# Row maxima of attention scores in 64x64 TensorE tiles instead of 64x128 tiles, with new orders of steps on every engine

## The chip, the cores and the metric

The kernel runs on one core of a Trainium2 chip. The metric is device time in microseconds (us) from the start to the end of one execution; smaller is better. TensorE (PE in the profile) multiplies matrices into eight PSUM banks of 128 partitions by 512 floats; VectorE (DVE), ScalarE (ACT) and GpSimd (POOL) do the elementwise work, and SyncE (SP) issues DMAs.

## The reference, cut to what matters

A layer norm feeds two branches, causal attention (16 query heads, 4 key heads, head size 16, two sequences of 1024 tokens) and a mixture of 8 experts of which each token uses 2. Their sum is added to the input.

```python
xn = _layernorm(x)
q, k = apply_rope(q, cos, sin), apply_rope(k, cos, sin)     # 16 and 4 heads of 16
attn = jnp.einsum('bhqd,bhkd->bhqk', q, k) / np.sqrt(HD)
attn = jnp.where(mask[None, None], -jnp.inf, attn)          # causal
attn = jax.nn.softmax(attn, axis=-1)                        # needs the maximum of each row
out = jnp.einsum('bhqk,bhkd->bhqd', attn, v) ... @ wo
x = x + out + experts(xn)                                   # top 2 of 8, silu(x1) * x3, w2
```

## The kernel before, in words

Attention is cut into 16 jobs (line 55): a sequence, one of its two chunks of 512 queries, and one of four groups of four heads that share a key head. A job first computes the maximum of every row of scores (steps `maxima`, letter m), then turns the maxima into two extra rows of the stacked queries (`rows`, M; `rows_turned`, t; `rows_placed`, u), so that the scores that are computed a second time (`scores`, s) come out with the maximum already subtracted. ScalarE takes their exponential, GpSimd masks the diagonal blocks, and `product` (v) multiplies the weights with the values.

A query or key with its high and low parts takes 64 partitions, so two heads lie one above the other in `QS`, and a score matmul uses 64 of TensorE's 128 rows. The profile writes this as `64*128`: 64 rows by 128 columns. Two such matmuls, one in each half of the rows, write two different banks. The products are `128*32`: four matmuls side by side in the columns, one for each head. Projections, transposes and experts are `128*128`.

A `maxima` step fills two banks with 512 keys each for the two heads of a pair and 128 queries on the partitions (lines 768 to 794), and VectorE reduces all 1024 columns in one instruction (L671). `FILLS` says which blocks of 128 queries by 128 keys make up a step. In a step on the diagonal, L784 first writes the mask into both banks (four matmuls of 256 columns), and L792 adds eight matmuls of 128 columns. A job in a first chunk takes 5 steps, in a second chunk 13, in all 144.

The order of the work on each engine is a string of letters (`ORDER`, line 113), one letter a step, and `BANKS` gives the banks of each TensorE step in that order. Every engine runs its string in order and waits for semaphores. Before its string GpSimd sets up masks and constants (lines 368 to 391).

Of the kernel before, what the change touches and what calls it, by code (L numbers as in the profile page):

```python
# [59 lines left out]

SPOTS = 8
HEAD_SPOTS = QT * SPOTS
FILLS = [[
    ([(0, 0, 1), (1, 1, 1), (2, 2, 1), (3, 3, 1)], True, (0, 16, 8)),
    ([(2, 0, 2), (3, 0, 2)], False, (17, 8, 1)),
    ([(1, 0, 1), (3, 2, 1)], False, (9, PILE * HEAD_SPOTS, 18)),
], [
    ([(4, 4, 1), (5, 5, 1), (6, 6, 1), (7, 7, 1)], True, (32, 16, 8)),
    ([(4, 0, 4)], False, (36, 2, 1)),
    ([(5, 0, 4)], False, (44, 2, 1)),  # L70
    ([(6, 0, 4)], False, (52, 2, 1)),
    ([(6, 4, 2), (7, 4, 2)], False, (49, 8, 1)),
    ([(7, 0, 4)], False, (60, 2, 1)),
    ([(5, 4, 1), (7, 6, 1)], False, (41, PILE * HEAD_SPOTS, 18)),
]]


def maxima_of(chunk):
    steps = []
    for blocks, diagonal, (first, apart, step) in FILLS[chunk]:  # L80
        each = [[(pair, *block) for block in blocks] for pair in range(PAIRS_OF_HEADS)]
        if apart == PILE * HEAD_SPOTS:
            steps.append((sum(each, []), diagonal, (first, apart, step)))
        else:
            steps += [(parts, diagonal, (first + PILE * HEAD_SPOTS * pair, apart, step)) for pair, parts in enumerate(each)]
    return steps


MAXIMA = [(o, f, *fill) for o, (_, c, _) in enumerate(JOBS) for f, fill in enumerate(maxima_of(c))]
# [9 lines left out]
def ends(product):  # L99
# [15 lines left out]
        "pxPxjjxxjxxjjxjjmmxmmjxmmxJxmJmxmmxJmmJxmmssJmsmsmsxJmmsJxmsssmsmsssmsssmsssmsvmsmssvssmssvmmJsmssms"  # L115
        "vmsssmvmsssmsvsmsrmsssmvssmsvmsssvmsssmrsssrmsmvssmsvssmssvmssmvssmvmssmsvsmssvmmsssvssmssmvmssmsssm"
        "sssmvmssmssvsmsmssvmsssvmsmssrmssvmsmssvsmssmsssssvsssvsssssmvvssmvssmrssrsmssmsmssvmssvmsmssvssmsms"
        "ssvmssmvmsmssvssmsmsvsmssvmsmssvmsmssvmssvmssmsssmssrssmvmssvmsssrvmssssvssssmsvvemssreasmsssaEssmss"
        "ssEremsssvmssvmsmsvvssmeEmsssvmsssvmserEysmmssareymssymssmssEavmssmsvssmEaysmsmeymssvvssmssvmssvmsss"
        "mvssmeaEmssvmsseearyssmssvssssmvEEssmssvsmssvssmssvmsemssssvmsmeEvsmssvmssEeassvvssssssEyeassssvvsss"  # L120
        "sEysssssseyassssvvssssarvvsssssseEyssssvvvvrErEayaaayayyyy"),
    ACT=(
        "xxNNNzljxlzxxjNjzjlxlNNxNjNzljjxzzxzlzxxjJzzJxlJzxzJlxssJslssxJsxssssJsssssssssslsssssssvJsssssslsss"
        "sssvssssssslsssvssssssslssssssvsssssssssssssssssslssssssssvsssssssssssssssslssssssssssssssssssvsssss"
        "ssssslssssssssssssGsssvsssssssssssssssssssvssssssssssssssvsssssssssvesseassssassssssesssssssvssessss"
        "sssevssseassssssasssssassessssssssssssvsessaseeasssssssssssssssssssssessssvsesssssesassssssesassssss"
        "ssssssssessavssssssasssssssssesvaaaaa"),
# [17 lines left out]
    "76-547653642765402705472076527064276046702654075427104613504275407425743072453704265-65046-246703246"  # L145
    "706324-063246-30623756076524-0654-265407635206376502-65246-05427650-26504-6254-05432-430264-06342630"
    "2653-0652746705274-0754-270547254-05247-5074275410-754-7534207-653-2605432604354032-463-06254-650426"
    "54-0652407532-730257-3072-57210-57032-573-073542704327643076-47610-476210765413--7463216537062570376"
    "5201736520365-1754-7430264310-2610-461362703657265074365403257627405-742517405274075--75210-473-0754"
    "2-75047352101765473276413-76541-7653174-5173-67154-63514376-1736572043-43210354--65432106546320--654"  # L150
    "3216543210654321-4765320--7653210767532----754321765473657")
# [31 lines left out]
def build(nc, x, w_proj, wo, w1, w3, w2, tables, out):  # L183
    ctx = ExitStack()
    with ctx:
        def sb(name, shape, dt=F32):
            return ctx.enter_context(nc.sbuf_tensor(name, shape, dt))
# [19 lines left out]
        MASKS = sb("MASKS", [P, ROWS + 2 * P], BF16)  # L207
        HIDE = MASKS[:, 0:ROWS]
        SHOW_TO = [MASKS[:, ROWS + a * P:ROWS + (a + 1) * P] for a in range(2)]
# [15 lines left out]
        PM = sb("PM", [P, 2, GRP, QT, SPOTS])  # L225
        PM2 = sb("PM2", [P, GRP, CQ, SPOTS // 4])
# [65 lines left out]
        def bank(step, at=0):  # L292
            return ps[:, places[step][at][0], :]
# [23 lines left out]
        def _(sp):  # L317
# [4 lines left out]
            sp.wait_ge(ruled, 7)  # L322
            sp.dma_start(MASKS[ROWS:P], MASKS[0:ROWS]).then_inc(halved, 16)

            for kind, n in steps_of("SP"):
# [14 lines left out]
                elif kind == "rows_placed":  # L340
# [3 lines left out]
                    for h in range(PILE):  # L344
                        for part in range(2):
                            row = h * ROWS + 3 * HD + part
                            pairs = slice(grp * PAIRS_OF_HEADS, (grp + 1) * PAIRS_OF_HEADS)
                            tokens = slice(b * SEQ + c * CHUNK, b * SEQ + (c + 1) * CHUNK)
                            sp.dma_start(QS[row:row + 1, pairs, tokens],
                                         MT[2 * (PILE * h + part):2 * (PILE * h + part) + 2, n % 2].rearrange("a i n -> a (i n)")).then_inc(m_rows[n % 2], 16)  # L350
# [14 lines left out]
        def _(pool):  # L365
# [9 lines left out]
            upper, last = slice(0, ROWS), ROWS - 2  # L375
            for t, op, first, fill in ((HIDE, ALU.is_ge, 0, -BIG), (SHOW_TO[0], ALU.not_equal, 0, 1.0),
                                       (SHOW_TO[1], ALU.not_equal, ROWS, 1.0)):
                g.affine_select(out=t[upper], in_=t[upper], compare_op=op, fill=fill, base=first,
                                pattern=[[-1, t.shape[1]]], channel_multiplier=1).then_inc(ruled, 1)
            pool.wait_ge(ruled, 3)  # L380
            for t, fill in ((HIDE, -BIG), (SHOW_TO[0], 0.0), (SHOW_TO[1][:, 0:ROWS], 1.0), (SHOW_TO[1][:, ROWS:P], 0.0)):
                g.affine_select(out=t[upper], in_=t[upper], compare_op=ALU.is_ge, fill=fill, base=last,
                                pattern=[[0, t.shape[1]]], channel_multiplier=-1).then_inc(ruled, 1)
# [9 lines left out]
            for kind, n in steps_of("POOL"):  # L393
# [50 lines left out]
                elif kind == "rows":  # L444
# [4 lines left out]
                    rows = MX[:, n % 2].rearrange("p i a h -> p i h a")  # L449
                    for h in range(PILE):  # L450
                        part = g.tensor_copy(MP[:, n % 2, :, h, 0, :], rows[:, :, h, :])  # L451
# [3 lines left out]
                    for h in range(PILE):  # L455
                        part = g.tensor_tensor(MP[:, n % 2, :, h, 1, :], rows[:, :, h, :], MP[:, n % 2, :, h, 0, :], ALU.subtract)
# [128 lines left out]
        def _(dve):  # L585
# [22 lines left out]
            for kind, n in steps_of("DVE"):  # L608
# [50 lines left out]
                elif kind == "maxima":  # L659
                    o, f, _, _, (first, apart, step_) = MAXIMA[n]  # L660
# [8 lines left out]
                    row = PM[:, grp % 2, 0]  # L669
                    spots = bass.AP(row.tensor, row.offset + first, [row.ap[0], [HEAD_SPOTS, PILE], [apart, 2], [step_, 2]])  # L670
                    v_.tensor_reduce(spots, two_banks(step).rearrange("p h (a s n) -> p h a s n", a=2, n=P), AX.X, ALU.max  # L671
                                     ).then_inc(m_max, 1)
                elif kind == "rows":
                    _, c, grp = JOBS[n]
                    tiles = slice(c * CQ, (c + 1) * CQ)

                    dve.wait_ge(m_max, M_DONE[n])

                    after(dve, m_parts, n - 1)
                    v_.tensor_reduce(MX[:, n % 2].rearrange("p i a (h o) -> p (a h) i o", o=1), PM[:, grp % 2, :, tiles, 0:(c + 1) * CQ],  # L680
                                     AX.X, ALU.max).then_inc(m_row, 1)
# [218 lines left out]
```

## Time and profile before

| | us |
|---|---|
| median of three runs (272.1 to 272.5) | 272.4 |
| span of the profiled execution, first to last instruction | 269.7 |
| left around that span, if the profiled execution took the median | 2.7 |
| TensorE busy | 248.7 (92%) |
| VectorE busy | 224.5 (83%) |
| ScalarE busy | 216.3 (80%) |
| GpSimd busy | 125.9 (47%) |

An engine's busy time is the time in which an instruction of it is under way. TensorE's matmuls overlap, and the recorded end of one lies well after the moment at which the next may start, so its rate is read from starts and not from durations. The granted clock is full speed in all forty slices of the page.

### The profile page before, as it was taken

To read this page: it belongs to the slowest core of one execution; us is meant where nothing else is said; L and a number is where in the kernel's file an instruction comes from. 1 tells how busy PE (TensorE), PEld (TensorE's weight loads), DVE (VectorE), ACT (ScalarE), POOL (GpSimd) and SP (SyncE) were. 2 spreads that over 40 slices of the span, in tenths; PEclk is the share of its full clock that TensorE was granted. 3 is DMA by queue.
4 is the path that set the end of the run, shared out by engine and by line. 5 is a ranking of instruction groups with operands and counts; after the bars stand their busy time and mean duration, and the time that the engine had idled before them with its cause. 6 is when DMAs were issued, how large, how long until landed. Compare 5 with 4: busy or idle time off the path is not lost.

```text
span 269.7 us, 6324 instructions
## 1 busy us (share of the span) xinstructions
PE 248.7 (92%) x2312; PEld 115.3 (43%) x2325; DVE 224.5 (83%) x312; ACT 216.3 (80%) x518; POOL 125.9 (47%) x260
## 2 busy tenths in 40 slices
PE   5675899999999999998999998999999999999996
PEld 5342556533444242334443344346433522444384
DVE  3843899999999999999999999999999889722152
ACT  1699889897998798998887889884758798899821
POOL 8575557497899441073330854624204333424130
PEclk9999999999999999999999999999999999999999
DMA  7627062432124101202125501101110320232114
GB/s 233 202 62 160 17 136 62 100 77 64 22 60 102 38 4 23 60 19 63 22 50 152 154 6 22 40 19 22 22 21 2 79 52 11 58 108 71 23 41 134
DMA packets 49102, 17.62 MB, mean 65 GB/s; under 512 B 43120, under 2 KB 48560, under 8 KB 49072
## 3 DMA queue, kind: packets, MB, share of 16 engines
q1 hardware_dynamic: 48384, 16.43, 25.2%
q10 hardware_dynamic: 688, 0.79, 0.9%
q8 instruction: 18, 0.29, 0.4%
q14 instruction: 12, 0.10, 0.1%
HBM read 4.46 MB, written 2.10 MB: 24 GB/s over the span
## 4 chain that ended last, share of the span: by engine, by line
PE 63%; DVE 17%; ACT 9%; issue 6%; POOL 3%; POOLq 0%; ACTq 0%; DVEq 0%
PE ps L826 19%; PE ps L807 11%; DVE PM L671 10%; PE ps L792 9%; PE ps L766 6%; ACT PR L557 5%; PE ps L866 5%; PE ps L845 5%; PE ps L864 3%; PE ps L784 2%; PE ps L835 2%; PE ps L853 1%; PE ps L756 1%; DVE STAT L633 1%; DVE AO L695 1%
## 5 line engine op out<-in xcount | busy, mean ns | idle before, releaser
L557 ACT ACTIVATE PR<-ps 128x512 f32<-128x512 f32 (+1 forms) x320 | 155.6, 578 | 25.6 <-PE ps L807 24.2
L671 DVE TENSOR_REDUCE PM<-ps 128x8 f32<-128x1024 f32 x144 | 168.6, 1217 | 4.2 <-PE ps L792 3.5
L826 PE MATMUL ps<-PR,VA 128*32 128x512 f32 (+3 forms) x768 | 76.2, 494 | 0.6 <-ACT PR L557 0.4
L807 PE MATMUL ps<-STACKS 64*128 64x512 f16 (+3 forms) x384 | 68.3, 327 | 1.1 <-ACT PR L557 0.4
L465 POOL TENSOR_SCALAR_AFFINE_SELECT PR<-PR 128x512 f32<-128x512 f32 x64 | 39.7, 637 | 58.4 <-ACT PR L557 58.4
L792 PE MATMUL ps<-STACKS 64*128 64x128 f16 (+2 forms) x640 | 58.0, 261 | 1.8 <-DVE PM L671 1.5
L792 PEld LDWEIGHTS ps<-STACKS 64*128 64x128 f16 x640 | 25.8, 94 | 34.8 <-DVE PM L671 20.1
L807 PEld LDWEIGHTS ps<-STACKS 64*128 64x128 f16 x384 | 22.3, 93 | 38.8 <-ACT PR L557 20.8
L480 POOL TENSOR_TENSOR HB<-MIXED,GATE 128x512 bf16<-128x512 f32 x16 | 16.7, 1042 | 34.4 <-DVE MIXED L725 27.1
L826 PEld LDWEIGHTS ps<-PR,VA 128*32 128x32 f32 x768 | 17.9, 108 | 28.3 <-issue 23.8
L766 PE MATMUL ps<-WP,XT 128*128 128x392 f32 x64 | 24.7, 512 | 4.6 <-ACT XT L503 4.1
L845 PE MATMUL ps<-W,XNB 128*128 128x512 bf16 x51 | 15.3, 380 | 1.9 <-issue 1.3
L440 POOL TENSOR_TENSOR MIXED<-MIXED 128x256 f16<-128x256 f32 x16 | 10.8, 672 | 12.7 <-ACT MIXED L548 12.6
L866 PE MATMUL ps<-WO,AT 128*128 128x256 f32 x64 | 16.5, 380 | 0.0
L766 PEld LDWEIGHTS ps<-WP,XT 128*128 128x128 f32 x64 | 10.9, 189 | 12.4 <-ACT XT L503 5.5
L725 DVE TENSOR_TENSOR MIXED<-MIXED,ps 128x512 f32<-128x512 f32 x16 | 10.8, 678 | 6.1 <-PE ps L845 4.9
L784 PE MATMUL ps<-MASKS 64*128 64x256 bf16 x128 | 13.2, 272 | 1.9 <-issue 1.2
L718 DVE SCALAR_TENSOR_TENSOR MIXED<-MIXED,ps 128x512 f32<-128x512 f32 x16 | 10.7, 671 | 3.8 <-ACT MIXED L576 3.8
L451 POOL CAST MPW<-MX 128x8 f16<-128x8 f32 x32 | 5.2, 191 | 18.4 <-DVE MX L680 18.3
L729 DVE TENSOR_TENSOR X<-ps,X 128x256 f32<-128x256 f32 x16 | 6.7, 421 | 6.2 <-PE ps L866 6.2
L564 ACT COPY OA<-ps 128x512 f32<-128x512 f32 x16 | 9.6, 597 | 2.7 <-PE ps L826 2.6
L503 ACT COPY XT<-ps 128x256 f32<-128x256 f32 x16 | 6.1, 379 | 6.9 <-PE ps L756 6.9
(94 smaller groups left out, 249.7 us busy)
## 6 DMA issues: line engine op xcount, KB each, us to landing
X<-x SPq DMA_DIRECT2D x8, 256.0 KB, 6.4
out<-X SPq DMA_DIRECT2D x16, 128.0 KB, 1.8
MIXED<-w SPq DMA_DIRECT2D x3, 512.0 KB, 3.8
STACKS<-MT SPq DMA_DIRECT2D x64, 2.0 KB
WP<-w_proj ACTq DMA_DIRECT2D x1, 392.0 KB, 4.4
WO<-wo ACTq DMA_DIRECT2D x1, 256.0 KB, 6.2
STACKS<-MIXED SPq DMA_TRANSPOSE x16, 3.3
MT<-MPW SPq DMA_TRANSPOSE x16, 2.4
```

What stands on the lines that cost most here:

```text
L440: g.tensor_tensor(TS[:, n % 2, 0:QH, 2, :], heads[:, 0:QH], TS[:, n % 2, 0:QH, 0, :], ALU.subtract)
L465: mask = g.affine_select(out=blk, in_=blk, compare_op=ALU.is_ge, fill=0.0, base=0, pattern=[[0, GRP], [1, P]], channel_multiplier=-1)
L480: g.tensor_tensor(HB[:, n % 2].rearrange("p (e f) -> p e f", e=E), HG[:, n % 3].rearrange("p (e f) -> p e f", e=E), GATE[:, n, :].unsqueez ...
L557: a.activation(PR[:, k % RING, j, 0:width], bank(step)[:, 0:width], ACT.Exp, scale=scale_bits).then_inc(s_exp, 1)
L671: v_.tensor_reduce(spots, two_banks(step).rearrange("p h (a s n) -> p h a s n", a=2, n=P), AX.X, ALU.max).then_inc(m_max, 1)
L766: mm = t_.matmul(bank(step)[:, 0:PROJ], XT[:, tile % 2, k, :], WP[:, k, :], start=(k == 0), stop=(k == KT - 1))
L784: t_.matmul(keys, SHOW_TO[half][rows], HIDE[rows].unsqueeze(1).broadcast_to([ROWS, CQ, ROWS]), start=half == 0, stop=False, skip_group_che ...
L792: mm = t_.matmul(bank(step, h)[:, at * P:(at + n_kb) * P], lhs, rhs, start=not diagonal and at == 0, stop=at + n_kb == CQ, skip_group_chec ...
L807: mm = t_.matmul(bank(step)[:, at:at + width], KS[rows, grp, (b * QT + kb) * P:(b * QT + kb + 1) * P], QS[rows, grp * PAIRS_OF_HEADS + j / ...
L826: mm = t_.matmul(o_bank(o)[VW * j:VW * (j + 1), CHUNK - width:CHUNK], VA[:, b * KVH + grp, kb, :], PR[:, n % RING, j, at:at + width], star ...
L845: mm = t_.matmul(bank(step), XNB[:, k, n * P:(n + 1) * P], w[:, k, :], start=(k == 0), stop=(k == KT - 1))
L866: mm = t_.matmul(bank(step)[:, 0:D], AT[:, n % 2, k, :], WO[:, k, :], start=False, stop=(k == KT - 1))
```

## The change

A `maxima` step now takes 64 queries instead of 128. The two pairs of heads of the group lie side by side in TensorE's columns: the pair a writes partitions 64a to 64a+63, and the head h of the pair writes bank h. A step is then four matmuls, one in each 64x64 quarter of the array, for each piece of keys. A row of 64 queries against the 512 keys before its chunk fills one step (`BEFORE`); the diagonal parts of rows 0 to 6 of a chunk are shorter than 512 keys, and `shared` puts two of them into one step. Row 3's part, 256 keys, has a step of its own that is half as wide. There are still 5 and 13 steps a job, 144 in all. The mask is now the 64x64 triangle alone, on the blocks at which a row ends, and two masks less have to be made.

The maxima of a step go to other places of `PM`, the array that is turned (`MPW`) holds eight blocks of 128 columns instead of four, and the rows are placed by DMAs of two rows with pieces of 64. The strings of all engines and the table of banks are new. The lengths of the strings and the numbers of each kind of step are the same.

```diff
+HALF = P // 2
+ROWS_OF_CHUNK = 2 * CQ
 SPOTS = 8
-HEAD_SPOTS = QT * SPOTS
-FILLS = [[
-    ([(0, 0, 1), (1, 1, 1), (2, 2, 1), (3, 3, 1)], True, (0, 16, 8)),
-    ([(2, 0, 2), (3, 0, 2)], False, (17, 8, 1)),
...
+def region(row):
+    return 2 * row + 1 if row < CQ else 2 * (ROWS_OF_CHUNK - 1 - row)
+def shared(short, long):
+    return [(short, 0, short + 1), (long, 0, long + 1)], HALF, (region(long) * SPOTS - short - 1, 8)
+DIAGONALS = [
+    ([(3, 0, 4)], 4 * HALF, (region(3) * SPOTS, 1)),
+    shared(2, 4),
+    shared(1, 5),
+    shared(0, 6),
+    ([(7, 0, 8)], CHUNK, (region(7) * SPOTS, 1)),
+]
+BEFORE = [([(row, -8, 8)], CHUNK, ((region(row) * SPOTS + (3 if row < CQ or row == 7 else 7)), 1)) for row in range(ROWS_OF_CHUNK)]
+FILLS = [DIAGONALS, BEFORE + DIAGONALS]
+MAXIMA = [(o, f, *fill) for o, (_, c, _) in enumerate(JOBS) for f, fill in enumerate(FILLS[c])]
...
-        "pxPxjjxxjxxjjxjjmmxmmjxmmxJxmJmxmmxJmmJxmmssJmsmsmsxJmmsJxmsssmsmsssmsssmsssmsvmsmssvssmssvmmsJmssms"
+        "pxxjPjxxxjxxjjjjxmmmmmjmxxJxmmmJxmJmmmxJxmmssJxmmssJssmmxJmssmsssmsssssmsmsssmvmsssvsmssmssvmmsmJmsv"
...
-        MPW = sb("MPW", [P, 2, CQ, P], F16)
+        MPW = sb("MPW", [P, 2, ROWS_OF_CHUNK, P], F16)
...
-                    v_.tensor_reduce(spots, two_banks(step).rearrange("p h (a s n) -> p h a s n", a=2, n=P), AX.X, ALU.max
+                    maxima = PM[:, grp % 2, c].rearrange("p h r s -> p h (r s)")[:, :, first:first + spots]
+                    v_.tensor_reduce(maxima, two_banks(step)[:, :, 0:spots * wide_].rearrange("p h (s n) -> p h s n", n=wide_), AX.X, ALU.max
...
+                    quarters = [(h, a, slice(ROWS * h, ROWS * (h + 1)), slice(HALF * a, HALF * (a + 1)))
+                                for h in range(PILE) for a in range(PAIRS_OF_HEADS)]
...
+                        for h, a, rows, half in quarters:
+                            bank_ = bank(step, h)[half].rearrange("p (s k) -> p s k", k=HALF)
+                            hidden_ = bank_[:, ends_at[0] - 1:ends_at[-1]:max(ends_at[-1] - ends_at[0], 1)]
+                            t_.matmul(hidden_, SHOW[rows], HIDE[rows].unsqueeze(1).broadcast_to([ROWS, len(parts), ROWS]),
+                                      start=True, stop=False, skip_group_check=True)
+                    for (row, first, count), end in zip(parts, ends_at):
+                        tokens = b * SEQ + c * CHUNK + row * HALF
+                        keys = b * SEQ + c * CHUNK + first * HALF
+                        for h, a, rows, half in quarters:
+                            mm = t_.matmul(bank(step, h)[half, (end - count) * HALF:end * HALF],
+                                           QS[rows, grp * PAIRS_OF_HEADS + a, tokens:tokens + HALF],
+                                           KS[rows, grp, keys:keys + count * HALF],
+                                           start=not masked_ and end == count, stop=end == ends_at[-1], skip_group_check=True)
```

Three places show what this does to the rows of the engines. First TensorE in the middle of the program, among the steps of a second chunk, before (L792 is a `maxima` step, L807 `scores`, L826 `product`):

```order
L792 MATMUL ps<-STACKS 128x512 x2
L807 MATMUL ps<-STACKS 128x512 x2
L792 MATMUL ps<-STACKS 128x512 x2
L807 MATMUL ps<-STACKS 128x512
L826 MATMUL ps<-PR,VA 32x256 x4
L807 MATMUL ps<-STACKS 128x512
L792 MATMUL ps<-STACKS 128x512 x2
L807 MATMUL ps<-STACKS 128x512 x2
L826 MATMUL ps<-PR,VA 32x512 x4
```

The same kind of place in the changed kernel (L779 is `maxima`, L795 `scores`, L814 `product`):

```order
L779 MATMUL ps<-STACKS 64x512 x4
L795 MATMUL ps<-STACKS 128x512 x2
L814 MATMUL ps<-PR,VA 32x512 x4
L779 MATMUL ps<-STACKS 64x512 x4
L795 MATMUL ps<-STACKS 128x512 x2
L779 MATMUL ps<-STACKS 64x512 x4
L795 MATMUL ps<-STACKS 128x512
L814 MATMUL ps<-PR,VA 32x384 x4
L814 MATMUL ps<-PR,VA 32x128 x4
L795 MATMUL ps<-STACKS 128x512
L779 MATMUL ps<-STACKS 64x512 x4
```

Maxima and scores still alternate, but they are no longer of one shape: a `maxima` step has four matmuls on 64 partitions of output, its neighbours have one or two on 128.

Second, TensorE at a diagonal step, before (L784 writes the mask, L792 the scores below it):

```order
L784 MATMUL ps<-MASKS 128x4x64 x4
L792 MATMUL ps<-STACKS 128x128 x8
L807 MATMUL ps<-STACKS 128x512 x2
L826 MATMUL ps<-PR,VA 32x256 x4
L784 MATMUL ps<-MASKS 128x4x64 x4
L792 MATMUL ps<-STACKS 128x128 x8
```

And in the changed kernel (L773 writes the mask, L779 the scores, the short row ahead of the long one):

```order
L773 MATMUL ps<-MASKS 64x2x64 x4
L779 MATMUL ps<-STACKS 64x128 x4
L779 MATMUL ps<-STACKS 64x384 x4
L814 MATMUL ps<-PR,VA 32x512 x4
L773 MATMUL ps<-MASKS 64x2x64 x4
L779 MATMUL ps<-STACKS 64x64 x4
L779 MATMUL ps<-STACKS 64x448 x4
L795 MATMUL ps<-STACKS 128x256 x3
L773 MATMUL ps<-MASKS 64x64 x4
L779 MATMUL ps<-STACKS 64x512 x4
```

The mask of a step went from four matmuls of 256 columns to four of 128 or 64, and the pieces behind it are now of unequal length.

Third, VectorE at the first job, before (L671 reduces a step, L656 to L658 rotate a projection, L680 joins the maxima of a job):

```order
L671 TENSOR_REDUCE PM<-ps 128x2x4 x2
L671 TENSOR_REDUCE PM<-ps 128x2x2x2 x3
L656 TENSOR_TENSOR MIXED<-ps,CSS 128x320
L657 TENSOR_TENSOR MIXED<-ps,CSS 128x20x8
L658 TENSOR_TENSOR MIXED<-ps,CSS 128x20x8
L680 TENSOR_REDUCE MX<-PM 128x4x4
```

And in the changed kernel (L659 reduces a step, L667 joins):

```order
L659 TENSOR_REDUCE PM<-ps 128x2
L659 TENSOR_REDUCE PM<-ps 128x2x8 x3
L659 TENSOR_REDUCE PM<-ps 128x2
L645 TENSOR_TENSOR MIXED<-ps,CSS 128x320
L646 TENSOR_TENSOR MIXED<-ps,CSS 128x20x8
L647 TENSOR_TENSOR MIXED<-ps,CSS 128x20x8
L659 TENSOR_REDUCE PM<-ps 128x2
L667 TENSOR_REDUCE MX<-PM 128x16
```

A job of a first chunk still has five reductions, and one of the two with a single maximum per head reads half as many columns; the first step of the next job has moved ahead of the joining one.

## Rows read from the trace of the kernel before

**Rows 1.** The page: busy time of the engines, and their busy tenths in 40 slices.

```profile
PE 248.7 (92%) x2312; PEld 115.3 (43%) x2325; DVE 224.5 (83%) x312; ACT 216.3 (80%) x518; POOL 125.9 (47%) x260
...
PE   5675899999999999998999998999999999999996
...
DVE  3843899999999999999999999999999889722152
```

**Rows 2.** Busy time by stretch: PE, PEld, DVE, ACT, POOL in us, (instructions); clock, DMA.

```profile
0.00:30.00 30.00, 18.93 (x91) 11.62 (x93) 15.30 (x53) 21.38 (x76) 19.81 (x53) 1.00 0.57 151
30.00:230.00 200.00, 193.27 (x1949) 83.35 (x1958) 194.97 (x232) 168.48 (x386) 96.29 (x194) 1.00 0.22 51
230.00:262.70 32.70, 32.17 (x251) 17.05 (x254) 12.52 (x25) 25.72 (x55) 9.77 (x15) 1.00 0.23 61
```

**Rows 3.** Timeline of TensorE, 186 to 190 us: start, us, what, count.

```profile
186.50 0.38 PE L807 MATMUL ps<-STACKS 64*128 64x512 f16 x2
186.81 0.61 PE L864 MATMUL ps<-W,HT 128*128 128x256 bf16 x4
...
188.22 0.39 PE L784 MATMUL ps<-MASKS 64*128 64x256 bf16 x4
188.44 0.39 PE L792 MATMUL ps<-STACKS 64*128 64x128 f16 x8
188.67 0.38 PE L807 MATMUL ps<-STACKS 64*128 64x512 f16 x2
188.88 0.38 PE L784 MATMUL ps<-MASKS 64*128 64x256 bf16 x4
```

**Rows 4.** Timeline of TensorE, 226 to 227 us and 250 to 251 us.

```profile
226.13 0.81 PE L845 MATMUL ps<-W,XNB 128*128 128x512 bf16 x3
226.87 0.64 PE L826 MATMUL ps<-PR,VA 128*32 128x512 f32 x4
...
250.04 0.81 PE L845 MATMUL ps<-W,XNB 128*128 128x512 bf16 x3 [0.16 <-issue]
250.69 0.60 PE L864 MATMUL ps<-W,HT 128*128 128x256 bf16 x4
```

**Rows 5.** Timeline of TensorE, 190.9 to 192 us, and of its weight loads at 119.9 us.

```profile
190.98 0.61 PE L826 MATMUL ps<-PR,VA 128*32 128x512 f32 x4
191.52 0.39 PE L792 MATMUL ps<-STACKS 64*128 64x512 f16 x2
191.75 0.38 PE L807 MATMUL ps<-STACKS 64*128 64x512 f16 x2
191.97 0.38 PE L792 MATMUL ps<-STACKS 64*128 64x512 f16 x2
...
119.92 0.13 PEld L826 LDWEIGHTS ps<-PR,VA 128*32 128x32 f32 x4 [0.30 <-POOL PR L465]
```

**Rows 6.** Groups by line and shape: busy us, mean ns of one, idle before and its releaser.

```profile
L671 DVE TENSOR_REDUCE PM<-ps 128x8 f32<-128x1024 f32 x144 | 168.6, 1217 | 4.2 <-PE ps L792 3.5
...
L826 PE MATMUL ps<-PR,VA 128*32 128x512 f32 x384 | 50.0, 602 | 0.6 <-ACT PR L557 0.4
...
L792 PEld LDWEIGHTS ps<-STACKS 64*128 64x128 f16 x640 | 25.8, 94 | 34.8 <-DVE PM L671 20.1 <-issue 6.8 <-ACT PR L557 5.3
...
L826 PEld LDWEIGHTS ps<-PR,VA 128*32 128x32 f32 x768 | 17.9, 108 | 28.3 <-issue 23.8 <-POOL PR L465 2.3 <-ACT PR L557 1.3
...
L680 DVE TENSOR_REDUCE MX<-PM 128x16 f32<-128x128 f32 x8 | 2.2, 272 | 0.0
L680 DVE TENSOR_REDUCE MX<-PM 128x16 f32<-128x64 f32 x8 | 1.7, 210 | 0.0
```

**Rows 7.** Waits: engine and line, who was waited for, us in total, times, longest.

```profile
PEld ps L807 <- DMA STACKS<-MT: 1.0, 2, 0.8
```

**Rows 8.** DMA issues: median us from issue to landing is the last column.

```profile
STACKS<-MIXED SPq DMA_TRANSPOSE x16, 3.3
MT<-MPW SPq DMA_TRANSPOSE x16, 2.4
```

**Rows 9.** Timeline of GpSimd's set-up, 0.9 to 4.4 us.

```profile
0.93 0.36 POOL L369 MEMSET MASKS<- 128x320 bf16 x1
1.23 0.95 POOL L370 MEMSET MPW<- 128x1024 f16 x1
...
2.71 0.72 POOL L378 TENSOR_SCALAR_AFFINE_SELECT MASKS<-MASKS 64x64 bf16<-64x64 bf16 x3
...
3.57 0.87 POOL L382 TENSOR_SCALAR_AFFINE_SELECT MASKS<-MASKS 64x64 bf16<-64x64 bf16 x4
```

More of the change, by code:

```diff
@@ L55 @@
 JOBS = [(b, c, g) for b in range(BATCH) for c in range(CHUNKS) for g in range(KVH)]
+HALF = P // 2
+ROWS_OF_CHUNK = 2 * CQ
 SPOTS = 8
-HEAD_SPOTS = QT * SPOTS
-FILLS = [[
-    ([(0, 0, 1), (1, 1, 1), (2, 2, 1), (3, 3, 1)], True, (0, 16, 8)),
-    ([(2, 0, 2), (3, 0, 2)], False, (17, 8, 1)),
[L66 to L89, printed above, removed]
+LOW, HIGH = CQ, ROWS_OF_CHUNK - CQ
+def region(row):
[12 more added lines that the diff above has]
+MAXIMA = [(o, f, *fill) for o, (_, c, _) in enumerate(JOBS) for f, fill in enumerate(FILLS[c])]
 M_DONE = [sum(m[0] <= o for m in MAXIMA) for o in range(len(JOBS))]
@@ L204, in build @@
         IDF = sb("IDF", [P, P])
[L207 to L209 removed]
+        MASKS = sb("MASKS", [P, 2 * ROWS], BF16)
+        HIDE, SHOW = MASKS[:, 0:ROWS], MASKS[:, ROWS:2 * ROWS]
         ONE = sb("ONE", [1, P])
@@ L374, in _ @@
                             pattern=[[-1, P]], channel_multiplier=1).then_inc(made, 1)
[L375 to L383, printed above, removed]
+            upper = slice(0, ROWS)
+            for t, op, fill in ((HIDE, ALU.is_ge, -BIG), (SHOW, ALU.not_equal, 1.0)):
+                g.affine_select(out=t[upper], in_=t[upper], compare_op=op, fill=fill, base=0,
+                                pattern=[[-1, ROWS]], channel_multiplier=1).then_inc(ruled, 1)
             g.memset(ONE[:], 1.0).then_inc(made, 1)
@@ L659, in _ @@
                 elif kind == "maxima":
-                    o, f, _, _, (first, apart, step_) = MAXIMA[n]
+                    o, f, parts, wide_, (first, spots) = MAXIMA[n]
                     _, c, grp = JOBS[o]
@@ L776, in _ @@
                         bank_free(step, h)
[L777 removed]
+                    quarters = [(h, a, slice(ROWS * h, ROWS * (h + 1)), slice(HALF * a, HALF * (a + 1)))
+                                for h in range(PILE) for a in range(PAIRS_OF_HEADS)]
+                    ends_at = [sum(part[2] for part in parts[:k + 1]) for k in range(len(parts))]
+                    masked_ = parts[0][1] == 0
+                    if masked_:
                         if n == 0:
                             pe.wait_ge(halved, 16)
[L780 to L785 removed]
@@ L786, in _ @@
-                    at = 0
-                    for pair, i, kb, n_kb in parts:
-                        for h in range(PILE):
-                            rows = slice(ROWS * h, ROWS * (h + 1))
-                            lhs = QS[rows, grp * PAIRS_OF_HEADS + pair, (b * QT + i) * P:(b * QT + i + 1) * P]
-                            rhs = KS[rows, grp, (b * QT + kb) * P:(b * QT + kb + n_kb) * P]
-                            mm = t_.matmul(bank(step, h)[:, at * P:(at + n_kb) * P], lhs, rhs, start=not diagonal and at == 0,
-                                           stop=at + n_kb == CQ, skip_group_check=True)
-                        at += n_kb
+                        for h, a, rows, half in quarters:
[3 more added lines that the diff above has]
+                                      start=True, stop=False, skip_group_check=True)
```

97 lines of the change are left out of this document (42 added, 55 removed).

## The prediction

> **What bounds the kernel now.** I read the busy line and the slices first. They show two engines that look full: TensorE from the fifth slice to the end, VectorE from the fifth to the thirty-fourth [rows 1]. Busy time by stretch makes it exact. From 30 to 230 us TensorE is busy 193.27 of 200 us and VectorE 194.97; from 230 to 262.7 us, where the last matmuls lie, TensorE is busy 32.17 of 32.7 us and VectorE 12.52 [rows 2]. So the last 33 us are TensorE's alone, and in the 200 before them both engines are at their end. Over 30 to 262.7 us TensorE is idle for only 232.7 - 193.27 - 32.17 = 7.3 us. Work added to TensorE therefore lengthens the run almost one for one; work taken from VectorE gives back no more than TensorE's waits for it, a part of those 7.3 us.
>
> Busy time of TensorE hides how it is spent, so next I read starts in its timeline. Steps of one shape follow each other without a hole: the two 512-column score matmuls of 188.67 are followed at 188.88, 0.21 us later; mask, eight pieces and scores start at 188.22, 188.44 and 188.67, 0.22 and 0.23 us apart [rows 3]. When the shape changes there is a hole. The same pair of score matmuls at 186.50, followed by a 128*128 matmul, takes until 186.81: 0.31 instead of 0.21 us [rows 3]. A change of the column split alone costs as much: three 512-column matmuls of 128*128 take 0.65 us when a 128*128 one follows (250.04 to 250.69), 0.74 when a 128*32 one does (226.13 to 226.87) [rows 4]. So a change of shape is 0.10 us, a change of columns alone 0.09.
>
> **The change part by part.**
>
> *Changes of shape on TensorE.* Before, maxima and scores were both 64*128, and the string of steps had 215 neighbours of unlike shape. Now the maxima are 64*64. The new string has 154 places where a maxima step and a scores step stand side by side, and 371 neighbours of unlike shape in all, 156 more. At 0.10 us each [rows 3, 4] that is 15.6 us. The bounds: nothing, if 64*64 and 64*128 count as one shape (no row of before shows that pair); and 0.12 us each, 18.7 us in all, with a load exposed. I take 0.10, since the nearest row, the change of columns alone, has 0.09.
>
> The Trainium skill (TensorEngine Tiling (Array Packing), Tiling Modes) says that a change of tiling mode, and not of tile, drains TensorE. The trace agrees for the modes it has, with 0.09 to 0.10 us; by the rule the term is the 15.6 us above, without it zero.
>
> *First load after a change.* Loads run beside matmuls, but the first one behind a change has nothing to hide it: the 64*128 pair at 191.52 is followed after 0.23 us, the next at 191.75 after 0.22 [rows 5]. That is 0.01 us, for wide weights; a load of the narrow kind lasts 108 instead of 94 ns [rows 6], 0.014 us more, so some 0.02 us a change into the quarters. There are 118 changes into 64*64: 118 x 0.02 = 2.4 us, less the 52 of them that already paid 0.01, so 2 us (0 to 3).
>
> *Matmul time of the maxima.* An ordinary step of before is 0.22 us [rows 5], a diagonal one 0.22 + 0.23 = 0.45 [rows 3]. A first-chunk job has two diagonal and three others: 0.90 + 0.66 = 1.56 us; a second-chunk job eight more: 3.32. If the four quarters run at once, 512 columns still take 0.22 us, 128 take 0.055 and 64 take 0.03. Then a shared step is 0.22 + 0.055 = 0.275, row 3's step 0.03 + 0.11 = 0.14, row 7's 0.03 + 0.22 = 0.25, and a job 3 x 0.275 + 0.14 + 0.25 = 1.215 us, or 2.975 with the eight others. Each job saves 0.345 us, all 16 save 5.5. Evidence that they run at once: two row halves do (two 512-column matmuls in 0.21 us [rows 3]), and four column strips do: four 512-column matmuls are over in 0.61 us, where one lasts 0.602 on the mean [rows 5, 6]. The other bound is two at a time, which would double the new matmul time: 8 x (1.215 + 2.975) = 33.5 us on top. I take the first, since both splits are in the rows.
>
> The small pieces don't drown in starts: four loads of 108 ns each, with matmuls among them, are over in 0.13 us [rows 5, 6], so a load and its matmul take (0.13 - 0.108) / 3 = 0.007 us to start, and a piece for four quarters 0.03, no more than its 64 columns take anyway.
>
> *VectorE.* 128 steps still read 1024 columns at 1217 ns; one a job reads 512. By L680, 64 more elements cost 272 - 210 = 62 ns [rows 6], 0.97 ns each, so a half-wide step saves 0.5 us, 16 of them 8.0 us; eight joining steps now read 128 instead of 64 elements, +0.5 us. VectorE loses 7.5 us. Bounds 6 and 9. TensorE hides it nearly whole: VectorE may finish earlier, but the products and experts that stand behind it are still to be done by TensorE. What comes back is TensorE's waits. I take half of its 7.3 us of idle, 3.5 us (0 to 6); some of the new holes fall into the other half.
>
> *The way from maximum to scores.* The turned array has eight blocks instead of four. The transposes of four blocks land after 2.4 us, those of STACKS with twelve after 3.3 [rows 8]: 0.11 us a block, so 0.45 us later. TensorE waited for these rows twice, 1.0 us in all [rows 7], so for most jobs there is room. I take 0.5 us (0 to 16 x 0.45 = 7).
>
> *Set-up.* GpSimd drops one of three selects and all four of L382, some 0.24 + 0.87 us, and 0.2 of the mask's memset, but its memset of the turned array doubles, +0.95 us [rows 9]. The first normalisation waits for the end of this. In sum -0.4 us, and the warming matmuls, which wait for a select behind that memset, start 0.75 us later. I take 0 (-1 to +1).
>
> Sum against the span: +15.6 + 2 - 5.5 - 3.5 + 0.5 + 0 = +9.1 us, rounded down to +8 as more holes may fall into waits than I can count: 269.7 + 8 = 277.7 us of span. The span lies 2.7 us below the median of the runs; with that around it, 280 us.
>
> **The rivals.**
>
> A. *The change is free between quarters and halves.* Both split the rows in two, and only the columns differ. For it: no row of before has this pair. Against it: 226.87, where only the columns change, has its hole [rows 4]. Then the sum is -5.5 - 3.5 + 1 = -8, and the time 264.5 us.
>
> B. *The holes fall into waits.* TensorE and VectorE are so balanced that every change that stands where TensorE would wait for a bank costs nothing, and VectorE's 7.5 us come back in full: 15.6 + 2 - 5.5 - 7.5 - 4 = +0.6. For it: VectorE at 97% in the long stretch [rows 2]. Against it: TensorE's idle is only 7.3 us. Time 272 us, give or take 2.
>
> C. *The quarters run two at a time*, so the kernel doesn't get what it sets out to get: TensorE pays 33.5 us more [terms above], 313 us; with one of two in part hidden, at least 295. Against it stand both splits at work in rows 3 and 5. This too is slower than before, as the forecast is; A is the one that ends on the other side, and it decides if the hole at a place such as a 64*64 step ahead of a 64*128 one is under 0.04 us: 156 x 0.04 = 6.2 us is what the shorter masks and waits pay.
>
> **How the numbers follow.** Forecast, the hole as measured: 0.62, 280 us, its own range 274 to 287 (terms at their ends: waits 6 instead of 3.5, loads 0, set-up -1; or 0.12 a change, path +2). A 0.18, B 0.12, C 0.08. The range 264 to 288 holds the forecast, B and half of A, and leaves out C. About 0.2% is what a measurement of this kernel can tell from no change. Slower: all of C, nearly all of the forecast, a quarter of B: 0.73. Faster: A and a third of B: 0.22. The same: 0.05.
>
> **What would show it.** In the changed profile: from the start of a 64*64 step of 512 columns to that of the scores behind it, 0.31 us if the hole is real, 0.22 if A holds, 0.43 or more if C does. VectorE's total falls to some 217 us, and its idle in front of L659 rises well above 4.2 us with TensorE named. TensorE's idle between 30 us and the last matmul falls below 7.3 us. The half-wide reduction lasts about 0.7 us. I am wrong if the hole is absent or if VectorE is still at 97% while TensorE has idle time.

## The result and the profile after

The changed kernel takes 279.75 us (median of five runs, 279.45 to 283.99) against 272.4 us before: a ratio of 1.028, with an interval of 1.025 to 1.032. The forecast was 280. The execution of 283.99 us, at a lower granted clock than the others (0.988 against 0.999 to 1.00), is left out of the ratio. The profiled execution of the changed kernel took 281.29 us with a span of 279.5, so the two spans lie 9.8 us apart and the two medians 7.4.

The page's busy line and two rows of slices, as in [rows 1]:

```profile
PE 261.0 (93%) x2633; PEld 110.7 (40%) x2645; DVE 219.9 (79%) x312; ACT 217.7 (78%) x518; POOL 126.1 (45%) x255
...
PE   4858699999999999999999999999999999999996
...
DVE  2564989899999898988999899999977888722432
```

Busy time by stretch, with the columns of [rows 2]. The second stretch ends a few matmuls ahead of the last one, which starts at 275.84 us, as that of [rows 2] ends ahead of 266.03:

```profile
30.00:235.00 205.00, 199.28 (x2217) 77.28 (x2222) 187.08 (x228) 169.30 (x389) 93.28 (x189) 1.00 0.29 61
235.00:272.00 37.00, 36.53 (x312) 17.61 (x316) 16.18 (x28) 28.12 (x62) 14.03 (x20) 1.00 0.26 51
```

VectorE is no longer full (187.08 of 205 us, where it had 194.97 of 200). TensorE is: it is idle for 205 - 199.28 + 37 - 36.53 = 6.2 us, against 7.3 before. The groups of the two engines show the same, and answer to [rows 6]:

```profile
L659 DVE TENSOR_REDUCE PM<-ps 128x2 f32<-128x1024 f32 x80 | 95.4, 1220 | 8.3 <-PE ps L779 7.6
L659 DVE TENSOR_REDUCE PM<-ps 128x16 f32<-128x1024 f32 x48 | 57.0, 1217 | 6.0 <-PE ps L779 5.7
L659 DVE TENSOR_REDUCE PM<-ps 128x2 f32<-128x512 f32 x16 | 10.9, 684 | 0.8 <-PE ps L779 0.5
...
L779 PEld LDWEIGHTS ps<-STACKS 64*64 64x64 f16 x768 | 19.0, 105 | 21.5 <-issue 8.5 <-ACT PR L546 6.3 <-DVE PM L659 5.3
```

The half-wide reduction takes 0.684 us, and VectorE now stands idle for 8.3 + 6.0 + 0.8 = 15.1 us ahead of its reductions, where it had 4.2, and TensorE's maxima are what it waits for. TensorE's timeline shows what TensorE does meanwhile (start, us, what, count; compare [rows 3]):

```profile
100.85 0.22 PE L773 MATMUL ps<-MASKS 64*64 64x64 bf16 x4
100.91 0.39 PE L779 MATMUL ps<-STACKS 64*64 64x512 f16 x4
101.23 0.61 PE L795 MATMUL ps<-STACKS 64*128 64x384 f16 x6
101.77 0.41 PE L779 MATMUL ps<-STACKS 64*64 64x512 f16 x4
...
103.10 0.41 PE L779 MATMUL ps<-STACKS 64*64 64x512 f16 x4
103.44 0.82 PE L795 MATMUL ps<-STACKS 64*128 64x256 f16 x5
```

A 64*64 step of 512 columns now holds up the scores behind it for 0.34 us (103.10 to 103.44).

### The profile page after: what moved, and what is told of

It reads as the page before. It is cut to its first block, busy times and chain, and to the rows that moved or that the text cites. A ratio compares the mean times of both kernels' runs of the same rounds, so it can differ in the third digit from the quotient of the medians.

```text
span 279.5 us, 6985 instructions
## 1 busy us (share of the span) xinstructions
PE 261.0 (93%) x2633; PEld 110.7 (40%) x2645; DVE 219.9 (79%) x312; ACT 217.7 (78%) x518; POOL 126.1 (45%) x255
## 4 chain that ended last, share of the span: by engine, by line
PE 76%; ACT 6%; DMA 5%; POOL 4%; issue 3%; DVE 3%; SPq 1%; POOLq 0%; ACTq 0%
PE ps L814 22%; PE ps L795 17%; PE ps L779 11%; PE ps L752 6%; ACT PR L546 5%; PE ps L854 4%; PE ps L833 4%; PE ps L773 4%; PE ps L823 3%; DMA MT<-MPW 2%; PE ps L852 2%; DMA STACKS<-MIXED 2%; PE ps L724 1%; SPq L342 1%; PE ps L742 1%
## 5 line engine op out<-in xcount | busy, mean ns | idle before, releaser
L659 DVE TENSOR_REDUCE PM<-ps 128x2 f32<-128x1024 f32 (+2 forms) x144 | 162.2, 1159 | 15.0 <-PE ps L779 13.8
L814 PE MATMUL ps<-PR,VA 128*32 128x512 f32 (+3 forms) x768 | 76.3, 494 | 0.4 <-ACT PR L546 0.2
L795 PE MATMUL ps<-STACKS 64*128 64x512 f16 (+3 forms) x384 | 66.0, 330 | 1.3 <-DMA STACKS<-MT 0.9
L779 PE MATMUL ps<-STACKS 64*64 64x512 f16 (+7 forms) x768 | 53.0, 322 | 1.2 <-ACT PR L546 1.2
L795 PEld LDWEIGHTS ps<-STACKS 64*128 64x128 f16 x384 | 19.3, 93 | 52.8 <-ACT PR L546 21.2
L814 PEld LDWEIGHTS ps<-PR,VA 128*32 128x32 f32 x768 | 17.9, 108 | 26.4 <-issue 22.5
L779 PEld LDWEIGHTS ps<-STACKS 64*64 64x64 f16 x768 | 19.0, 105 | 21.5 <-issue 8.5
L752 PE MATMUL ps<-WP,XT 128*128 128x392 f32 x64 | 26.0, 536 | 1.5 <-ACT XT L492 1.4
L773 PE MATMUL ps<-MASKS 64*64 64x128 bf16 (+1 forms) x320 | 18.6, 225 | 2.6 <-DMA STACKS<-MIXED 2.4
L773 PEld LDWEIGHTS ps<-MASKS 64*64 64x64 bf16 x320 | 9.1, 103 | 25.5 <-issue 12.0
L715 DVE TENSOR_TENSOR X<-ps,X 128x256 f32<-128x256 f32 x16 | 6.8, 422 | 12.6 <-PE ps L854 12.5
L833 PE MATMUL ps<-W,XNB 128*128 128x512 bf16 x52 | 15.1, 381 | 1.4 <-issue 0.6
L439 POOL CAST MPW<-MX 128x8 f16<-128x8 f32 x32 | 5.7, 222 | 21.8 <-DVE MX L667 21.7
L752 PEld LDWEIGHTS ps<-WP,XT 128*128 128x128 f32 x64 | 11.4, 197 | 9.8 <-ACT XT L492 3.2
```

Source lines behind the costliest of these rows:

```text
L659: v_.tensor_reduce(maxima, two_banks(step)[:, :, 0:spots * wide_].rearrange("p h (s n) -> p h s n", n=wide_), AX.X, ALU.max).then_inc(m_ma ...
L752: mm = t_.matmul(bank(step)[:, 0:PROJ], XT[:, tile % 2, k, :], WP[:, k, :], start=(k == 0), stop=(k == KT - 1))
L773: t_.matmul(hidden_, SHOW[rows], HIDE[rows].unsqueeze(1).broadcast_to([ROWS, len(parts), ROWS]), start=True, stop=False, skip_group_check= ...
L779: mm = t_.matmul(bank(step, h)[half, (end - count) * HALF:end * HALF], QS[rows, grp * PAIRS_OF_HEADS + a, tokens:tokens + HALF], KS[rows, ...
L795: mm = t_.matmul(bank(step)[:, at:at + width], KS[rows, grp, (b * QT + kb) * P:(b * QT + kb + 1) * P], QS[rows, grp * PAIRS_OF_HEADS + j / ...
L814: mm = t_.matmul(o_bank(o)[VW * j:VW * (j + 1), CHUNK - width:CHUNK], VA[:, b * KVH + grp, kb, :], PR[:, n % RING, j, at:at + width], star ...
```

## The experiments

**The hole by itself.** A hole is the time that TensorE loses at a change of shape. This is the kernel before, with each matmul of a maxima step (its masks too) cut into two, one for each 64 of the array's columns: the same sums in 64*64 tiles, in the order of before, with 397 neighbours of unlike shape instead of 215.

```diff
-  lhs = QS[rows, pair, i * P:(i + 1) * P]
-  t_.matmul(bank(step, h)[:, at * P:(at + n_kb) * P], lhs, rhs, ...)
+  for q in range(2):
+      part = slice(64 * q, 64 * (q + 1))
+      lhs = QS[rows, pair, i * P + 64 * q:i * P + 64 * (q + 1)]
+      t_.matmul(bank(step, h)[part, at * P:(at + n_kb) * P], lhs, rhs, ...)
```

> The kernel before, with its steps, orders and banks as they are; only each matmul of a maxima step is issued as two, one for each 64 columns of the array, so that maxima are 64*64 and scores stay 64*128. Same columns streamed, same work on every other engine. Changes of shape in the string: 397 instead of 215. Theory (a change of shape costs 0.10 us, and TensorE is the bound): 182 x 0.10 = 18.2 us, plus 2 us of first loads, less up to 5 us that fall into waits: 287 us, 284 to 291. Rival (the new orders and banks made the time): 272 to 274 us. Rival (the half-tile matmuls themselves are slow, not the changes): over 290 us, with a step of 512 columns taking more than 0.3 us start to start among its own kind.

Measured: 284.61 us (284.25 to 285.11), ratio 1.045 (1.042 to 1.049), inside the range that theory gave. The second kernel cuts the scores of L807 in the same way, so that maxima and scores are again of one shape and the number of changes is again 215.

> As e1, but the scores are issued in 64x64 tiles too, so that maxima and scores are of one shape again and the string has its 215 changes. Theory: the time of before, 272.4 us, plus some 0.01 to 0.02 us of narrow loads behind each of some 104 changes into this shape: 272 to 275 us. Rival (64x64 matmuls are slow in themselves): as slow as e1 or slower, 287 us or more.

Measured: 273.19 us, ratio 1.004 (1.002 to 1.006), as expected. The two kernels differ in the shape of the scores alone. The first two lines are TensorE's timeline with only the maxima cut, the last two that with both cut:

```profile
101.07 0.41 PE L796 MATMUL ps<-STACKS 64*64 64x512 f16 x4
101.41 0.40 PE L811 MATMUL ps<-STACKS 64*128 64x384 f16 x4
```

```profile
97.93 0.41 PE L796 MATMUL ps<-STACKS 64*64 64x512 f16 x4
98.17 0.39 PE L813 MATMUL ps<-STACKS 64*64 64x384 f16 x8
```

The same four matmuls take 0.34 us ahead of a 64*128 step and 0.24 ahead of a 64*64 one. The change of columns alone costs 0.10 us, and cutting by itself little: 1.2 us in the whole kernel (273.19 against 272.04 measured beside it).

**The tiles and the orders apart.** The changed tiles with the five old orders and the old table of banks (397 changes of shape instead of 371), and the old tiles with the new orders and banks (217):

```diff
 ORDER = dict(
     PE=(
-        "pxxjPjxxxjxxjjjjxmmmmmjmxxJxmmm...
+        "pxPxjjxxjxxjjxjjmmxmmjxmmxJxmJm...
```

> The changed kernel's tiles, masks and arrays with the orders and the table of banks of before. 397 changes of shape instead of 371. Theory: 26 x 0.10 = 2.6 us more than the changed kernel, and orders made for other lengths of steps: 284 us, 281 to 288. Rival (the new orders and banks are what costs): 272 us or less.

> The kernel before, tiles and steps as they are (maxima 64*128), with the new orders and the new table of banks. 217 changes of shape instead of 215. Theory (the tiles' changes of shape are what costs, not the new orders): 272 to 275 us. Rival (the new orders by themselves cost several us, and what e3 did not give back is theirs): 276 us or more.

Measured: 283.35 us (ratio 1.040, 1.036 to 1.044), as expected, and 283.91 us (1.042, 1.037 to 1.047), far from the theory and in the rival's range. The wait and the stretch that stand behind most of the second, in its own trace (engine and line, who was waited for, us in total, times, longest; then a stretch with the columns of [rows 2]):

```profile
PE ps L784 <- issue: 7.4, 2, 3.7
```

```profile
30.00:40.00 10.00, 7.17 (x64) 4.32 (x64) 6.90 (x9) 5.46 (x20) 5.11 (x9) 0.83 0.69 98
```

In the old tiles the first diagonal step of a job reads four token tiles; in the new ones row 3's step reads two. The new orders put that step early, and with the old tiles TensorE stands there twice for 3.7 us. The profile names nobody for these waits ("issue"); what the kernel waits for at that place is a token tile, and the transpose of one, issued at 58.06 us and with 3.3 us to landing on the median of before [rows 8], fits the second start of L784 at 61.38. So the new orders need the new tiles. With them they are worth 283.35 - 279.75 = 3.6 us, of which 26 fewer changes explain at most 2.6.

**The changed tiles without the holes.** The changed kernel with its scores in 64*64 tiles too, in the new order (217 changes of shape) and in the old one (215):

```diff
-  mm = t_.matmul(bank(step)[:, at:at + width], KS[rows, grp, kb * P:(kb + 1) * P], ...)
+  for a in range(2):
+      half = slice(64 * a, 64 * (a + 1))
+      mm = t_.matmul(bank(step)[half, at:at + width], KS[rows, grp, kb * P + 64 * a:kb * P + 64 * (a + 1)], ...)
```

> The changed kernel with its orders and banks, only that each scores matmul is issued as two of 64x64, so that scores and maxima are of one shape: 217 changes instead of 371. Theory: 154 x 0.10 = 15.4 us less on TensorE, of which some return as waits for VectorE, ScalarE or DMAs: 266 us, 262 to 270, so faster than before. Rival (the new orders, the longer way from maximum to scores, or the transposes made it slower): 277 us or more.

> The changed kernel's tiles with scores in 64x64 tiles too (as e3) and with the orders and banks of before: 215 changes of shape. e3 gave back 6 us and not 15, with TensorE waiting 4.0 us for the DMAs that place the rows and 2.5 us for stacked tiles of the first job. Theory now (e3 is held by places of its order at which a transfer is late): another order has other such places, and the 5.5 us of shorter matmul time come out in part: 268 us, 264 to 271. Rival (the longer way from maximum to scores holds any order at about the time of before): 272 to 275 us.

Measured: 274.56 us (271.89 to 277.34, ten runs; ratio 1.006, 1.003 to 1.010) and 274.6 us (273.91 to 276.77, ten runs; 1.009, 1.005 to 1.012). Both missed, and this is the run that corrects the prediction: taking all the new holes away brings back 5 to 6 us, not 15. The waits of TensorE's matmuls for rows in the first of the two (in [rows 7] only weight loads wait for them), and its timeline and a stretch around the longest of them. The trace is of an execution of 276.98 us, 2.4 above the median:

```profile
PE ps L797 <- DMA STACKS<-MT: 4.0, 5, 2.7
```

```profile
78.07 0.63 PE L779 MATMUL ps<-STACKS 64*64 64x512 f16 x8
78.52 0.38 PE L797 MATMUL ps<-STACKS 64*64 64x256 f16 x6
...
79.41 0.30 PE L797 MATMUL ps<-STACKS 64*64 64x256 f16 x2
82.37 0.40 PE L797 MATMUL ps<-STACKS 64*64 64x512 f16 x2 [2.67 <-DMA STACKS<-MT]
...
83.94 0.63 PE L797 MATMUL ps<-STACKS 64*64 64x512 f16 x2
```

```profile
80.00:90.00 10.00, 7.63 (x114) 3.95 (x114) 6.33 (x10) 6.01 (x14) 3.93 (x7) 0.83 0.01 2
```

The line of 78.07 shows that four quarters do run at once: eight matmuls of 512 columns are over in 0.45 us. The wait at 82.37 is for job 4's rows: the scores catch up with the way from maximum to scores, which in the changed kernel still had 0.9 us of waits in all. Behind the wait the granted clock falls.

**VectorE's share.** The half-wide reduction reads its 256 columns twice, so that it lasts as long as the others (1218 ns): in the changed kernel, where VectorE's busy time rises from 219.9 to 227.5 us, and in the version with all quarters and old orders.

```diff
+  if spots * wide_ < CHUNK:
+      v_.tensor_reduce(maxima, two_banks(step)[:, :, 0:wide_].unsqueeze(2).broadcast_to([P, PILE, 2, wide_]), AX.XY, ALU.max)
```

> The changed kernel, only that the half-wide reduction of each job reads its 256 columns of each bank twice, so that VectorE pays for a full step: 16 x 0.5 = 8 us more on VectorE, nothing else. Theory (TensorE is the bound, VectorE's gain is hidden): 280 to 283 us. Rival (VectorE's half-wide steps are worth their 8 us here): 286 to 288 us.

> e7 with the full-width reduction of e9: 8 us more on VectorE, where TensorE has no extra changes of shape. Theory: VectorE is then as near the bound as before, so 2 to 6 us over e7. Rival (VectorE's gain is worth nothing with these orders either): within 1 us of e7.

Measured: 284.33 us (281.91 to 286.35) against 279.75, between theory and rival; and 277.01 us (275.65 to 277.63) against 274.6. Part of both differences is the granted clock. The first version's one execution at 1.00 took 281.91 us, inside the theory's range, where the changed kernel took 279.45 to 281.29 at 0.999 to 1.00; its other three had 0.982 to 0.988. In the second pair the executions at 1.00 took 275.65 us and, on the median of six, 274.06. So of 7.6 us on VectorE some 0.6 to 2.5 us show at like clock, and the rival of the first run isn't borne out.

**The longer way.** The kernel before, its turned array doubled to eight blocks of 128. The four new ones hold zeros that nobody reads, and nothing else changes.

```diff
-  MPW = sb("MPW", [P, 2, CQ, P], F16)
+  MPW = sb("MPW", [P, 2, 2 * CQ, P], F16)
```

> The kernel before, its turned array widened from four blocks of 128 to eight, of which the four new ones hold zeros that nobody reads: the way from maximum to scores is as long as after the change, by the transposes (3.1 instead of 2.4 us) and by GpSimd's doubled memset, and nothing else is changed. Theory, that most jobs have room for it: 272.5 to 274 us. Rival, that the longer way by itself costs what the versions without extra changes of shape lack (they ended at 273 to 275 rather than 266 us): 275 to 277.5 us.

Measured: 273.57 us, ratio 1.007 (1.004 to 1.009), 1.5 us, as the theory had it. Its trace has both halves of that price: the landing of the transposes (median, in the last column, as in [rows 8]), and among the waits of TensorE's matmuls that of the first ones for GpSimd's set-up (2.8 us before) and that of scores for rows (none before):

```profile
MT<-MPW SPq DMA_TRANSPOSE x16, 3.1
```

```profile
PE ps L738 <- POOL IDF L373: 3.7, 1, 3.7
...
PE ps L807 <- DMA STACKS<-MT: 1.0, 3, 0.4
```

The first joining reduction of L680 starts at 36.0 us instead of 35.2: 0.8 of the 1.5 us are there by then, and are the doubled memset's.

**Attempts at a faster version.** Three reorderings aim at the waits that the traces name. The first moves a normalisation and a projection of TensorE ahead of the first job's second maxima step in the changed kernel, which waits there 2.4 us for stacked tiles. The second does that in the version with all quarters and the new order (274.56), and also moves two maxima steps of job 5 ahead of the scores step that waits at 82.37. The third, also from the version at 274.56, leaves TensorE's order and issues job 4's transposes one place earlier on SP's queue, ahead of a transpose of stacked tiles.

```diff
-  "pxxjPjxxxjxxjjjjxmmmmmjmxxJxmmmJxmJmmm...
+  "pxxjPjxxxjxxjjjjxmjxmmmmmxJxmmmJxmJmmm...
...
-  "kkkkkktukttukuktukktutkutkutkukkttuu...
+  "kkkkkktukttukuktuktkutkutkutkukkttuu...
```

> The changed kernel with two steps of TensorE moved with their banks: a normalisation and a projection go ahead of the first job's second maxima step. Theory, that the wait of L773 for stacked tiles in the first 40 us (2.4 us in two) is what the prediction's term for the set-up lacked: 278 us (277 to 279), 1 to 2.5 us under the changed kernel's 279.75. Rival, that the stacked tiles of the next steps come no earlier and the wait only moves on: 279.5 to 280.5 us.

> The changed kernel with its scores in 64x64 tiles too (274.56 us), and four steps of TensorE moved with their banks: a normalisation and a projection go ahead of the first job's second maxima step, which waited for stacked tiles (2.5 us in two waits), and two maxima steps go ahead of the first scores step of the job whose rows come late (a wait of 2.7 us, with a granted clock of 0.83 in the ten us around and behind it). Theory, that waits for transfers hold this version and not the work of TensorE: 4 to 6 us come back, 269 us (267 to 272), ratio 0.98 to 0.998, and no wait of L797 for MT over 1 us. Rival, that the longer way from maximum to scores moves the wait to the next job: 273 to 275 us, with the same sum of waits of L797 in other places.

> The changed kernel with its scores in 64x64 tiles (274.56 us), and one step of the queue SP moved: the transposes of the rows of job 4, which were issued at 74.19 us behind two transposes of stacked tiles though their data were there at 72.92 and landed after 4.4 us, go ahead of the second of the two. The wait of L797 for job 4's rows at 82.37 us (2.7 us, and a granted clock of 0.83 in the ten us behind it) should go. Theory, that single waits for transfers and the lower clock behind them are what the version without extra changes of shape lacks: 3 to 5 us come back, 270.5 us (269 to 272.5), ratio 0.988 to 1.001, and no row under 1.00 between 80 and 90 us. Rival, that the second stacked tile, now 1.5 us later, or job 5's rows are waited for in its place, as in the version with two moved pairs of TensorE steps: 273.5 to 275.5 us.

Measured: 286.02 us (283.40 to 286.86) against 279.75; 279.1 us (276.84 to 281.71) against 274.56; and 275.11 us (274.55 to 275.59) against 274.56. None gains, and two lose 6.3 and 4.5 us. In the first, the wait for stacked tiles is gone from TensorE's list, and a longer one stands there, of the moved normalisation for a step of ScalarE whose place wasn't moved; the second has the same row:

```profile
PE ps L752 <- ACT VA L520: 2.5, 1, 2.5
```

That wait alone is no loss against the 2.4 us that it replaced, but others join it. In the first, the first product starts at 61.98 us instead of 58.00, and the spans of the two profiled executions differ by 3.9, so the loss arises ahead of that product.

In the third, SP's timeline shows the moved step (L328) issued at 71.17 and its successor, which waits for the landing, at 76.17:

```profile
69.14 1.39 SPq L322 DMA_TRANSPOSE STACKS<-MIXED  x1
71.17 1.24 SPq L328 DMA_TRANSPOSE MT<-MPW  x1
72.45 1.61 SPq L322 DMA_TRANSPOSE STACKS<-MIXED  x1
76.17 2.64 SPq L342 DMA_DIRECT2D STACKS<-MT  x4
```

```profile
PE ps L797 <- DMA STACKS<-MT: 3.5, 4, 2.2
```

Between two transposes of stacked tiles the rows' transposes took 5.0 us to land, instead of 4.4 in their old place and 3.1 on the median of the changed kernel, and the longest wait shrank from 2.7 to 2.2 us only. No version here beats the kernel before.

## Why the prediction was right, and where it was not

The time came out as forecast, and most terms of the sum came near, some of them by errors that cancel. What failed is a step that the total doesn't show: that work added to TensorE lengthens the run almost one for one. I worked out the real sum from all recorded starts of TensorE's matmuls. A hole at a change of shape is the gap between a start and the moment at which the columns before it are through, at 2.4 columns a nanosecond (512 columns in 0.21 us, as in [rows 3]), up to 0.11 us; what is over that, or over 0.03 us between steps of one shape, is a wait. Each total of waits is lowered by the time of the matmuls that the trace lacks in one group of 64, which the starts would show as waits (up to 3.2 us). In the last row but one the execution lay 2.4 us above the median, and time lost at a lower clock counts among its waits.

| us | changes recorded | holes at them | waits | span |
|---|---|---|---|---|
| before | 219 | 21.7 | 27.1 | 269.7 |
| before, maxima cut | 401 | 40.3 | 19.7 | 282.8 |
| before, both cut | 219 | 21.5 | 25.9 | 270.9 |
| changed | 375 | 37.6 | 23.1 | 279.5 |
| changed, old orders | 401 | 40.5 | 23.2 | 281.9 |
| changed, both cut, new orders | 221 | 21.7 | 34.5 | 275.0 |
| changed, both cut, old orders | 219 | 21.5 | 32.5 | 273.3 |

*Changes of shape, +15.6: right.* 37.6 - 21.7 = 15.9 us for 156 more changes, 0.10 us each, and the pair of cut kernels shows it for 64*64 against 64*128 itself, which no row of before could. Rival A's condition, a hole under 0.04 us, isn't met. By the Trainium skill (TensorEngine Tiling (Array Packing), Tiling Modes) a change of mode drains TensorE and a change of tile doesn't; the trace agrees, with 0.34 against 0.24 us for the same four matmuls.

*First loads, +2, and the maxima's matmul time, -5.5: together right within 0.3 us, by two errors that cancel.* By the same count TensorE's time under the maxima's columns fell from 38.9 to 34.6 us, 4.3 instead of 5.5: row 7's step takes 0.28 us (100.85 to 101.23, less its hole) where I had 0.25. The scores, which often come first behind a change, rose by 1.0, where I had 2 for loads; that this rise is the loads isn't shown. That the quarters run four at once was right, and rival C is out.

*VectorE, -7.5: right, though the busy time doesn't show it.* Busy time fell by 224.5 - 219.9 = 4.6 us only. But recorded reductions overlap where they follow each other: 144 of 1217 ns are 175.2 us, and [rows 6] has them busy for 168.6. In the changed kernel VectorE waits more and fewer of them overlap, so busy time hides part of the saving. Where they follow each other as before, it shows: with both cut and the old orders VectorE is busy for 217.3 us, 7.2 less than before, and the full-width reductions add 7.6 to the changed kernel.

*Set-up, 0: missed.* The first matmul starts at 3.5 instead of 2.8 us, and the doubled memset by itself moves the first joining reduction by 0.8 us. I had named the later start and let the dropped selects pay for it; but these stand behind the memset, and the select that TensorE waits for stands right behind it.

*The way from maximum to scores, +0.5: missed in size.* The transposes land after 3.1 instead of 2.4 us, 0.7 and not 0.45 us later, and the four row transfers are issued in 2.64 instead of 2.37 us. In the kernel before this costs about 0.7 us beside the memset's 0.8, by difference. The waits of TensorE's matmuls for rows come to 0.9 us in the changed kernel, and without the holes to 4.0 (new orders) and 2.2 (old ones).

*Waits, -3.5 and the +0.5 of the way: the sum near by luck, the reason wrong.* The waits fell from 27.1 to 23.1, by 4.0, where I had 3.0 as half of an idle time that is itself wrong. But the step "work added to TensorE lengthens the run almost one for one" fell. It read TensorE's idle time from 30 us on off its busy time, 7.3 us; by starts, from which I had read the holes, there are 14.6 us of waits in that stretch (27.1, less 12.5 in the first 30 us). Recorded ends lie up to 0.2 us after the moment at which the next may start, so a wait shorter than that counts as busy. There was room for holes to replace waits, and they did: cutting the maxima alone added 18.8 us of holes to the kernel with both cut and took 6.2 us of waits away. In the changed tiles, 19.0 us of holes (old orders) took away 9.3, and 15.9 (new orders) took away 11.4, of which some belongs to the execution in that row. By the measured times, what a hole of 0.10 us costs is 0.06 us in the old tiles and 0.03 to 0.05 in the new ones.

*Rival A's price: the largest miss, though no measurement of the change alone could have shown it.* I had 264.5 us for the change without its holes. It is 274.6, slower than before. The 15.6 us for the holes and the savings were worked out each for itself and added. But the holes cover waits which would otherwise appear, and the savings of 4.3 us on TensorE and some 7.5 on VectorE bring no net gain: the steps cut to one shape without the new tiles (273.19) are no slower than with them (274.6). Where they go is shown in part: 0.8 us to the set-up, and some 2 to waits for rows (2.2 us, against 0.3 with the old tiles cut in the same way and order); with the new orders a lower clock stands behind such a wait. What holds the rest isn't settled. Three moves against single waits brought nothing, but that doesn't clear those waits: two of the moves made new waits at the start, and the third took only 0.5 us off its own. Rival B, which I gave 0.12, had the mechanism that acts here; the waits that went are between a third of the holes (6.2 of 18.8) and seven tenths of them (11.4 of 15.9), where B needed nearly all.

Two more marks that the prediction named came as it said: VectorE's idle time ahead of L659 rose from 4.2 to 15.1 us with TensorE named, and TensorE's fell below 7.3. The step in front of the scores took 0.34 us and not 0.31, since four quarters need 0.24 us where two halves need 0.21.

## What to carry to other kernels

Before tiles of another shape are put on TensorE, count the places at which steps of unlike shape stand side by side: here 156 of them, at 0.10 us, cost more than the smaller matmuls and reductions saved, and cutting the neighbours to the same shape took most of it back. Read an engine's slack from the starts of its instructions and not from its busy time, which hid half of the waits here. Terms worked out one by one may add up to the right time while each has another cover than one thinks; a run that takes the largest of them away shows it. The same holds for an engine off the bound: VectorE's busy time hid over a third of what its reductions saved.

## What the runs showed of the hardware that I had not expected

Behind a wait of TensorE the granted clock can fall to the lower of its two levels for a while. In the version with both cut, 2.7 us of waiting at 82.37 us are followed by a mean of 0.83 over the ten microseconds from 80; two matmuls of 512 columns took 0.63 us there (83.94), which are on record with 0.40 at full speed (82.37). The old tiles with the new orders show the same after 3.7 us. At a mean of 0.83 with levels of 1.0 and 0.5, a third of the ten microseconds ran at half speed, which takes up to 1.7 us of work besides the wait.

The clock doesn't fall behind every such wait. Early in the program TensorE waits 2.6 us for a step of VectorE, in this trace as in the changed kernel's. Over the three stretches of ten microseconds from 10 to 40 the clock is 1.00 in the changed kernel's, and 0.96, 0.87 and 0.83 in this one. So executions of one kernel differ: this version took 271.89 us in one with a mean granted clock of 0.994, and 277.34 in one with 0.981.
